# Macaron layer on one core: feed-forward openings and the passage into attention reordered

**Profiler page.** One profiled execution on the slowest core, in us unless ns is written; L12 is line 12 of the kernel. 1 busy time (PEld: TensorE's weight loads), 2 busy tenths in 40 slices (PEclk: granted clock), 3 DMA queues, 4 the chain that ended last, 5 costly groups with the idle time before them and its releaser, 6 DMA issues. The chain is left out here.

```text
span 732.9 us, 11791 instructions
## 1 busy us (share of the span) xinstructions
PE 661.1 (90%) x3882; PEld 564.6 (77%) x3882; DVE 482.9 (66%) x1289; ACT 394.7 (54%) x884; POOL 290.7 (40%) x259
## 2 busy tenths in 40 slices
PE   9789967799899999989989999998998998969990
PEld 5578844578788889879879888987987987768870
DVE  6644457746857757776785775776778677854444
ACT  4444423565747647566674774765657554345430
POOL 1265264474334325436434432443643000066325
PEclk9799997899999999999999999999999999989995
DMA  8856541233303033031230312303113000856724
GB/s 310 330 140 148 110 145 36 57 87 72 71 32 72 8 94 72 1 101 23 52 101 1 73 28 73 73 1 101 42 33 72 1 1 30 317 178 174 132 94 143
DMA packets 36747, 66.50 MB, mean 91 GB/s; under 512 B 5904, under 2 KB 17040, under 8 KB 36560
## 3 DMA queue, kind: packets, MB, share of 16 engines
q1 hardware_dynamic: 32176, 53.42, 24.8%
q0 software_dynamic: 4512, 12.33, 8.2%
HBM read 37.68 MB, written 11.27 MB: 67 GB/s over the span
## 5 line engine op out<-in xcount | busy, mean ns | idle before, releaser
L1392 ACT ACTIVATE at_probs<-at_S,at_low 128x128 f32<-128x128 f32 (+7 forms) x128 | 95.2, 744 | 43.4 <-DVE at_low L1523 43.2
L1534 DVE TENSOR_TENSOR at_pt<-at_TR,at_pt 128x512 fp32r<-128x512 f32 (+1 forms) x192 | 100.5, 551 | 21.7 <-ACT at_pt L1401 19.3
L1523 DVE CUSTOM_DVE_ANT_0 at_S<-at_S,st_mask 128x128 f32<-128x128 f32 (+7 forms) x128 | 96.3, 752 | 5.3 <-PE at_S L1635 5.0
L1401 ACT ACTIVATE at_pt<-at_TR 128x512 fp32r<-128x512 f32 (+1 forms) x192 | 86.9, 489 | 23.6 <-PE at_TR L1666 23.0
L1666 PE MATMUL at_TR<-all_consts,at_probs 128*128 128x128 f32 x576 | 84.4, 274 | 13.4 <-DVE at_pt L1534 8.5
L585 POOL DMA_INDIRECT f_rows<-xn_dram,f_sources x62 | 59.4, 958 | 74.0 <-DVE f_sources L797 44.2
L1666 PEld LDWEIGHTS at_TR<-all_consts,at_probs 128*128 128x128 f32 x576 | 66.7, 140 | 22.5 <-issue 16.7
L211 POOL TENSOR_TENSOR st_rot<-st_rot,st_cs 128x512 f32<-128x512 f32 x15 | 19.3, 1286 | 158.8 <-ACT st_x L1415 149.2
L1633 PE MATMUL at_S<-all_qk 128*128 128x512 f32 (+1 forms) x192 | 72.7, 379 | 2.7 <-issue 1.5
L1351 POOL TENSOR_TENSOR st_rot<-st_rot 128x512 f32<-128x512 f32 x28 | 35.5, 1289 | 80.2 <-ACT st_rot L1434 80.2
L1635 PE MATMUL at_S<-all_qk 128*128 128x512 f32 (+1 forms) x192 | 67.1, 349 | 0.0
(11 more groups left out here) (233 smaller groups left out, 1738.3 us busy)
## 6 DMA issues: line engine op xcount, KB each, us to landing
all_qk<-st_rot SPq DMA_DIRECT2D x120, 128.0 KB, 2.4
un_w_routed<-in_w_ffn SPq DMA_DIRECT2D x16, 768.0 KB, 11.2
y_dram<-f_rows SPq DMA_DIRECT2D x30, 256.0 KB, 2.5
st_raw_qk<-in_w_qk SPq DMA_DIRECT2D x9, 512.0 KB, 3.6
st_raw_vo<-in_w_v SPq DMA_DIRECT2D x8, 256.0 KB, 3.0
st_raw_vo<-in_w_o SPq DMA_DIRECT2D x8, 256.0 KB, 3.0
f_w_raw<-in_w_ffn SPq DMA_DIRECT2D x4, 384.0 KB, 4.5
xn_dram<-f_rows SPq DMA_DIRECT2D x3, 512.0 KB, 7.8
```

The lines of the kernel that those rows point to most:

```text
L1392: act.activation(probs_of(i, n), scores_of(i, n), ACT.Exp, bias=low[:, i % 4:i % 4 + 1], scale=-1.0, accum_out=total[:, i % 4:i % 4 + 1]). ...
L1401: act.activation(pt_cells(HI, i // QT, kt0, n, i % QT), TR[:, (BATCH[i] + c) % 2, 0:n, :], ACT.Copy)\
L1523: dve.tensor_tensor_reduce(scores_of(i, n), scores_of(i, n), mask[:, N - n:N], 1.0, 3.0e38, ALU.add, ALU.min, low[:, i % 4:i % 4 + 1]).the ...
L1534: dve.tensor_tensor(pt_cells(LO, i // QT, kt0, n, i % QT), TR[:, (BATCH[i] + c) % 2, 0:n, :], pt_cells(HI, i // QT, kt0, n, i % QT).bitcas ...
```

**Timings so far.**

| what | us |
|---|---|
| time, median of 3 runs (734.73 to 736.84) | 735.81 |
| the profiled execution: its own time | 734.61 |
| its span | 732.9 |
| TensorE busy in the span | 661.1 (90%) |
| VectorE busy | 482.9 (66%) |
| ScalarE busy | 394.7 (54%) |
| GpSimd busy | 290.7 (40%) |
| first feed-forward phase: first gather issued, first hidden transpose | 29.69, 41.98 |
| attention begins on TensorE | 136.10 |
| second feed-forward phase begins on VectorE | 623.04 |
| second phase: first hidden transpose | 655.69 |

**Task.**

```python
x = x + 0.5 * ffn(layernorm(x))
x = x + attn(layernorm(x))
x = x + 0.5 * ffn(layernorm(x))

def ffn(flat):
    logits = flat @ router_w.T
    scores = softmax(logits)
    _, topk_idx = top_k(logits + router_bias, 2)
    combine = the two scores of topk_idx, divided by their sum
    for e in range(16):
        h = silu(flat @ Wu[e]) * (flat @ Wg[e])
        out = out + combine[:, e:e + 1] * (h @ Wd[e])
    return out + silu(flat @ Su) * (flat @ Sg) @ Sd

def attn(x):           # 16 heads, head values 128 wide
    qs, ks = x @ wq_sem, x @ wk_sem                  # S columns, 64 per head
    qg, kg = rope(x @ wq_geo), rope(x @ wk_geo)      # X columns, 64 per head
    v = x @ wv
    scores = g * (qs @ ks.T) / 8 + (1 - g) * (qg @ kg.T) / 8     # g = sigmoid(gate), causal
    return (softmax(scores) @ v) @ wo
```

**Modification.** In `ffn_phase`: the head has 14 fillers in place of 20, and one of the later groups of three goes, with its wait for the variances. TensorE loads 6 weight addresses, does the second down projection of the shared expert, and loads the other 25 addresses by fives between the first blocks. VectorE makes the gather's indices ahead of `passed`, and takes the combine weights (and the gates) in steps inside the loop of blocks. In the first phase's end, X and S of the first half are projected after tile 3, the values after tiles 5 and 6, and S of the second half there too, no longer in attention; GpSimd rotates as soon as X is read, and not after the last combine; VectorE's rotation and the first move of rotated rows are done before attention. At the end of attention, the low part of the last output is taken ahead of the scaling of four tiles, and the last output projection ahead of their transposes.

```diff
-BUSY_HEAD, BUSY_STATS, BUSY_ROUTE, BUSY_TAIL, BUSY_HALF = 20, 3, 7, 5, 12
+BUSY_HEAD, BUSY_STATS, BUSY_ROUTE, BUSY_TAIL, BUSY_HALF = 14, 3, 7, 5, 12
+FIRST_REGS, MORE_REGS = 6, 5
...
+    def project_values(self, pe, c, out):
+        for j in range(2):
+            t = 2 * c + j
+            for k in range(KD):
+                cols = slice(t * P, (t + 1) * P)
+                hi, lo = (self.wv[:, part, k * 2 * DV:(k + 1) * 2 * DV] for part in (HI, LO))
+                here = out[:, j * 2 * DV:(j + 1) * 2 * DV]
+                pe.matmul(here, self.norm.xh[:, k, cols], hi, start=(k == 0), stop=False)
+                pe.matmul(here, self.norm.xh[:, k, cols], lo, start=False, stop=False)
+                last = pe.matmul(here, self.norm.xl[:, k, cols], hi, start=False, stop=(k == KD - 1))
         last.then_inc(self.m_ready, 1)
...
                 start.next_loads(sp)
+                start.geo_move(sp, 0, 0)
...
             if start is not None:
-                pool.wait_ge(x_updated, NT)
                 start.rope(pool, 0)
+                for which in range(2):
+                    start.geo_low(pool, 0, which)
...
                     start.norm.tile_root(act, t)
-                    if t == 5:
-                        for which in range(2):
-                            start.geo_out(act, 0, which, chunk_bank(("X", 0, which)))
+                    if t in (4, 5):
+                        start.geo_out(act, 0, t - 4, chunk_bank(("X", 0, t - 4)))
+                    if t == 6:
+                        start.sem_high(act, 0, 0, chunk_bank(("S", 0, 0)))
                 act.activation(start.warm[:], start.s_sem[:, 0:1], ACT.Exp)
-                start.sem_high(act, 0, 0, chunk_bank(("S", 0, 0)))
...
                     start.geo_out(act, 1, which, chunk_bank(("X", 1, which)))
+                start.geo_high(act, 0, 1)
+                for is_k in range(2):
+                    start.sem_high(act, is_k, 1, chunk_bank(("S", is_k, 1)))
...
             product(0)
+            dve.wait_ge(inverse_ready, 1)
+            dve.tensor_copy(sources[:], inverse[:, 0:NB]).then_inc(sources_ready, 1)
             step(dve.tensor_tensor(passed[:], ends[0:1, 1:NE + 1].unsqueeze(1).broadcast_to([1, NB, NE]),
                                    block_iota[0:1, :].unsqueeze(2).broadcast_to([1, NB, NE]), ALU.is_le))
-            dve.wait_ge(inverse_ready, 1)
-            dve.tensor_copy(sources[:], inverse[:, 0:NB]).then_inc(sources_ready, 1)
...
             add_shared(0)
-            dve.wait_ge(exp_ready, 1)
-            (the combine weights in five steps, and start.gates(dve))
...
                     result_out(i - 1)
+                if i == 3:
+                    dve.wait_ge(exp_ready, 1)
+                    for k in range(TOPK):
+                        last = dve.tensor_tensor(placed[:, k, :, :], pick[:, k, :, :], prob[:], ALU.mult)
+                    step(last)
+                if i == 5:
+                    step(dve.tensor_reduce(picked[:], placed[:], X, ALU.add))
+                if i == 7:
+                    step(dve.tensor_tensor(ksum[:], picked[:, 0, :], picked[:, 1, :], ALU.add))
+                    step(dve.reciprocal(ksum[:], ksum[:]))
+                if i == 9:
+                    for k in range(TOPK):
+                        last = dve.scalar_tensor_tensor(cw[:, k, :], picked[:, k, :], 0.5, ksum[:], ALU.mult, ALU.mult)
+                    step(last)
+                if i == 11 and start is not None:
+                    start.gates(dve)
...
                     dve.wait_ge(shared_added, 4)
+                    if start is not None:
+                        for b in range(KD):
+                            start.norm.low(dve, b)
...
-                    if t == 4:
-                        for b in range(KD):
-                            start.norm.low(dve, b)
             if start is not None:
                 start.norm.tile_scaled(dve, NT - 1)
+                dve.wait_ge(start.gate_ready, 1)
+                start.sem_low(dve, 0, 0, chunk_bank(("S", 0, 0)))
                 for b in range(KD, 2 * KD):
                     start.norm.low(dve, b)
-                dve.wait_ge(start.gate_ready, 1)
-                for is_k in range(2):
-                    start.sem_low(dve, is_k, 0, chunk_bank(("S", is_k, 0)))
+                start.sem_low(dve, 1, 0, chunk_bank(("S", 1, 0)))
+                start.rope(dve, 1)
...
                 pe.wait_ge(norm.stats_done, NT)
-                keep_busy(7, BUSY_STATS)
-                pe.wait_ge(norm.veps_ready, 1)
                 keep_busy(7, BUSY_STATS)
...
-            pe.load(w_regs, w_at[0:1, 0:NB])
-            w_of = [pe.snap(r, min_val=0, max_val=(NE - 1) * WCOLS) for r in w_regs]
+            pe.load(w_regs[0:FIRST_REGS], w_at[0:1, 0:FIRST_REGS])
+            w_of = [pe.snap(r, min_val=0, max_val=(NE - 1) * WCOLS) for r in w_regs[0:FIRST_REGS]]
+            project_down(1)
             pe.wait_ge(prod_done, 2)
+
+            def more_registers():
+                lo = len(w_of)
+                hi = min(lo + MORE_REGS, NB)
+                pe.load(w_regs[lo:hi], w_at[0:1, lo:hi])
+                w_of.extend(pe.snap(r, min_val=0, max_val=(NE - 1) * WCOLS) for r in w_regs[lo:hi])
...
                     tokens_in(i + 2)
-                if i == -2:
-                    project_down(1)
                 if 0 <= i + 1 < NB:
                     up_gate_block(i + 1)
+                if i >= 0 and len(w_of) < NB:
+                    more_registers()
...
                     start.norm.turn(pe, t)
-                    if t < 4:
+                    if t < 2:
                         keep_busy(3, BUSY_TAIL)
-                    if t == 4:
+                    if t == 3:
+                        keep_busy(3, BUSY_TAIL)
                         pe.wait_ge(start.wqk_lo, 1)
+                        pe.wait_ge(start.wv_lo, 1)
                         pe.wait_ge(start.norm.xlo_ready, KD)
-                        start.project(pe, ("X", 0, 0), chunk_bank(("X", 0, 0)))
-                        start.project(pe, ("X", 0, 1), chunk_bank(("X", 0, 1)))
-                    if t == 5:
+                        for task in PRO_CHUNKS[0:2]:
+                            start.project(pe, task, chunk_bank(task))
                         pe.wait_ge(shared_added, 4)
-                        for is_k in range(2):
-                            start.project(pe, ("S", is_k, 0), chunk_bank(("S", is_k, 0)))
+                        for task in PRO_CHUNKS[2:4]:
+                            start.project(pe, task, chunk_bank(task))
+                    if t in (5, 6):
+                        start.project_values(pe, t - 5, chunk_bank(("V", t - 5)))
                 pe.wait_ge(start.norm.xlo_ready, 2 * KD)
-                start.project(pe, ("X", 1, 0), chunk_bank(("X", 1, 0)))
-                start.project(pe, ("X", 1, 1), chunk_bank(("X", 1, 1)))
+                for task in PRO_CHUNKS[6:8]:
+                    start.project(pe, task, chunk_bank(task))
+                pe.wait_ge(start.x_read, 2)
+                for task in PRO_CHUNKS[8:10]:
+                    start.project(pe, task, chunk_bank(task))
...
-PRO_CHUNKS = [("X", 0, 0), ("X", 0, 1), ("S", 0, 0), ("S", 1, 0), ("X", 1, 0), ("X", 1, 1), ("S", 0, 1), ("S", 1, 1),
-              ("V", 0), ("V", 1)]
+PRO_CHUNKS = [("X", 0, 0), ("X", 0, 1), ("S", 0, 0), ("S", 1, 0), ("V", 0), ("V", 1),
+              ("X", 1, 0), ("X", 1, 1), ("S", 0, 1), ("S", 1, 1)]
...
             after.half_variance(dve, 0)
+            dve.wait_ge(ot_hi, 4 * GROUPS)
+            dve.tensor_tensor(ot[:, LO, :], S[:, 0, :], ot[:, HI, :].bitcast(F32), ALU.subtract)\
+               .then_inc(m_read, 1)
             for half in range(2):
                 dve.wait_ge(geo_moved[half], MOVES * GROUPS)
             after.half_scaled(dve, 0)
-            (the low part of ot, as above)
...
+            for c in range(2):
+                project_out(1, c, n + 2, (END_BANK + 1 + c) % 2, (False, n + c))
             for t in range(4):
                 after.turn(pe, t)
-            (the two project_out, as above)
```

More of the change, by code:

```diff
@@ L268, in __init__ @@
         self.warm = a.sb("warm", [P, 1])
+        self.places = None
         self.wqk_hi = a.sem("wqk_hi")
@@ L288, in project @@
             last = pe.matmul(out, lo, self.norm.xh[:, k, cols], start=False, stop=(k == KD - 1))
+        last.then_inc(self.m_ready, 1)
+    def project_values(self, pe, c, out):
[8 more added lines that the diff above has]
+                last = pe.matmul(here, self.norm.xl[:, k, cols], hi, start=False, stop=(k == KD - 1))
         last.then_inc(self.m_ready, 1)
@@ L517, in chunk_bank @@
             return bank[:, PRO_BANKS[t], :]
+        if start is not None:
+            start.places = {t: chunk_bank(t) for t in PRO_CHUNKS}
         def UG(n, which):
@@ L1102 @@
 O_SPLIT, W_SPLIT = (0, 3), (1, 4)
```

(48 more changed lines are left out.)

**After the run.** The kernel now needs 0.58% less time.

The changed kernel takes 732.32 us, median of 7 runs (730.25 to 736.43), against 735.81 before: a ratio of 0.9942, 95% interval 0.9921 to 0.9964. It is faster, by 3.5 us, where 9.2 had been forecast; the forecast range ended at 731.5. The profiled execution took 736.43 us, with a span of 734.7; it is the slowest of the seven, so its span is no measure of the change. What can be read from it is single stretches.

A forecast was written before the change was run, and what follows sets the result against it. TensorE was taken to bound the kernel (661.1 of 732.9 us busy), with gains only where it waits. Terms 2.7 + 3 + 0.8 + 2.5 + 0.2 = 9.2 us off 735.8; predicted 726.8 us, range 722.5 to 731.5.

The forecast's parts named there:

- the size of the loads: Second opening: blocks at the low clock and 25 register loads between blocks, together estimated to cost 1 us.
- The second opening, its start: Second phase's routed experts: projection under the gather, first hidden transpose near 652, not 655.69; net gain 2.7 us.
- The first opening: Start of the routed experts in the first feed-forward phase, which has the gates too: gain 3 us.
- The passage: First feed-forward phase into attention: earlier rotation, values and half the moves bring the first score about 2.5 us earlier.
- The end of attention: End of attention: gain only 0.2 us, since VectorE's work there is only permuted.
- The head: Head of the kernel: fewer fillers gain 0.8 us.
- The way to a slower kernel: Sparse TensorE: four blocks per opening at half clock, 13 us in all, plus loads, passage no shorter: 741 us; slower: 0.03.

The follow-up runs named there:

- a second kernel without them: Changed kernel with the old passage into attention put back and without the loads of the other 25 weight addresses: 726.67 us, ratio 0.9869.
- Freeing the first score of its own two waits: Changed kernel with both moves of the first half's rotated rows before the boundary and VectorE's first minimum before the values' low part: 731.43 us, ratio 0.9940.

**Why the prediction was wrong in size.**

**The main cause.** The direction was right. The kernel fell short of the forecast because the loads of 25 weight addresses, which the change puts between the first blocks of routed experts, hold TensorE there and take back most of what the earlier start of these blocks brought. TensorE transposes the hidden rows of each block once; the hidden transposes are counted here. From the first to the seventh hidden transpose the changed kernel takes 11.1 and 10.9 us in the first phase and 11.8 in the second (two traces). With the loads taken out (the blocks from the seventh on use the first six addresses again) and all else kept, it takes 9.33 in both phases, and 9.33 again in a second kernel without them. So they cost 1.6 to 1.8 and 2.5 us, 4.0 to 4.2 together. In both traces of the changed kernel the first blocks of the first phase ran in part at half clock; in the kernel with the head's fillers put back, where they ran at full clock, the same stretch took 11.9 us, and the loads cost 2.6. In time, taking them out gave 2.5 us (ratio 0.9937 to 0.9903), and 6.7 us with the old passage into attention (0.9960 to 0.9869); the mean is 4.6. Each of these ratios is known to about 1.5 to 2 us, so the 2.5 alone would not be clear of noise; the 6.7 is. Without the loads the change is worth 7.1 us with the new passage and 9.6 with the old one.

Where the 3.5 us that were gained come from is only in part shown. With the loads in, the seventh hidden transpose of the second phase comes 1.1 us nearer to the phase's beginning (42.1 us to 41.0); in the first phase it comes no nearer to the first gather. The rest lies in stretches that differ from one execution to the next. The mean granted clock was 0.961 to 0.971 in the executions of the changed kernel and 0.952 to 0.961 in those of the kernel before; how much of the gain goes with the clock, no run here shows.

**The step that failed: the size of the loads.** The forecast set blocks at the low clock and the loads together at 1 us in the second opening, from no row that priced a load, and gave the first opening only as a net 3 us. The loads alone take 2.5 us in the second opening, about 0.1 us each. Before, all 31 loads stood in one batch in front of the first gathered block, inside TensorE's wait for the gather (timeline of TensorE before, both phases):

```profile
34.62 0.66 PE L989 MATMUL f_bank<-all_consts,f_rows 128*128 128x128 f32 x2 [3.34 <-DMA f_rows<-xn_dram,f_sources]
...
649.12 0.66 PE L989 MATMUL f_bank<-all_consts,f_rows 128*128 128x128 f32 x2 [2.93 <-DMA f_rows<-xn_dram,f_sources]
```

In the second phase the rows had landed at 648.52, with 0.60 us of "issue" behind them, so a little of the batch may have shown there too. Moving a cost out of a wait into the stream of a busy engine made it visible.

**The second opening, its start: right.** The forecast put the shared expert's down projection under the gather's latency and took the combine arithmetic out of the way; the first hidden transpose was to come near 652 instead of 655.69, 3.7 us earlier. Measured from the first gather it comes 2.9 us earlier (11.39 to 8.45), and the gather itself 0.5 us earlier in its phase (21.26 to 20.74 us behind the phase's beginning), 3.4 together. Behind the loads, the seventh transpose is only 0.6 us nearer to the gather (20.84 to 20.22).

**The first opening: forecast 3 us, measured nothing or less.** From the first gather to the seventh hidden transpose it took 21.75 us before, and 22.8 and 22.3 in two traces after. The loads take 1.6 to 1.8 of it. Most of the rest is the clock. These are windows from the first block's transposes to its hidden transpose (columns: PE, PEld, DVE, ACT, POOL busy; PEclk, DMA share, GB/s), for the two traces of the changed kernel, then with the head's fillers put back, then without the loads:

```profile
37.25:43.05 5.80, 5.05 (x15) 3.73 (x15) 1.58 (x3) 2.48 (x6) 4.36 (x5) 0.50 0.39 103
35.13:39.94 4.81, 4.34 (x15) 3.37 (x16) 0.36 (x2) 1.77 (x6) 3.73 (x4) 0.65 0.42 105
34.69:38.50 3.81, 2.75 (x14) 2.02 (x15) 1.18 (x3) 2.33 (x6) 2.90 (x4) 1.00 0.44 104
35.42:38.58 3.16, 2.67 (x14) 2.13 (x15) 0.35 (x2) 1.74 (x6) 2.36 (x3) 1.00 0.48 109
```

In the changed kernel the first hidden transpose comes 11.6 and 11.4 us behind the gather, against 12.3 before; in the two kernels at full clock there it comes 9.75 and 9.70 behind it (10.45 in a third, the old passage without the loads). So the half clock took 1.6 to 1.9 us. Whether the fewer fillers bring it about is not shown: of six traces with fewer fillers, two were at full clock there. At full clock and without the loads the seventh hidden transpose came 19.0 us behind the gather, 2.7 nearer than before: the 3 us of the forecast were nearly there to be had.

A smaller part is a chain that the forecast passed over. The timeline of ScalarE after, ahead of the first block:

```profile
35.47 1.04 ACT L391 ACTIVATE st_wqk<-st_raw_qk 128x1024 fp32r<-128x1024 f32 x1
36.41 0.61 ACT L393 ACTIVATE st_wv<-st_raw_vo 128x512 fp32r<-128x512 f32 x1
37.04 1.28 ACT L666 ACT_TABLE_LOAD   x1
38.34 0.20 ACT L666 ACTIVATE f_warm<-f_bias_b 128x1 f32<-128x1 f32 x1
38.45 0.64 ACT L672 ACTIVATE f_xt<-f_bank 128x256 f32<-128x256 f32 x2
```

The high parts of attention's weights and a table load stand on ScalarE in front of the first block's copy (`f_xt`). It comes 7.0 us behind the first gather, 6.3 before, and 7.0 as well in the two kernels above at full clock; in the third, at 10.45, it comes 7.8 us behind.

**The passage: forecast 2.5 us, not settled.** The forecast let the first score of attention come 2.5 us earlier, through an earlier rotation on GpSimd. The rotation came 4 to 8 us earlier behind the first gather of results, but the first score did not: it came 50.25, 47.4 and 48.2 us behind that gather in three kernels with the old passage, and 50.0, 47.1, 48.9 and 49.6 in four with the new one. In time, with the old passage put back the kernel was 1.7 us slower by the ratios; with the old passage and no loads, 2.5 us faster than the new passage without loads. The two contradict each other and are both near the width of their intervals. To attention's fourth minimum, from the same gather, the kernels with the old passage took 55.5, 52.2 and 53.4 us, those with the new one 54.3, 51.4, 53.1 and 53.9: 0.5 us less in the mean. The granted clock in this stretch lies between 0.81 and 0.90 and hides an effect of that size; at 0.90, the highest, the old passage took 52.2 and the new one 51.4. Freeing the first score of its own two waits gave nothing (731.43 us against 731.38), so these waits are not what limits the passage; what does is open.

**The end of attention: forecast 0.2 us less, measured 0.4 more.** From the end of the last value products to the second phase's beginning it takes 5.07 us before and 5.45 to 5.47 in the changed kernel. The forecast looked at VectorE alone, whose work is only permuted. With the output projection in front of the transposes, ScalarE's copies come last. The last rows of ScalarE and of VectorE before:

```profile
619.83 1.09 ACT L196 ACTIVATE all_xh<-at_S 128x512 fp32r<-128x512 f32 x2 [1.22 <-PE at_S L189]
```

```profile
621.83 0.87 DVE L1544 SCALAR_TENSOR_TENSOR all_x<-at_M,at_inv,all_x 128x256 f32<-128x256 f32 x2
```

and after, with the first row of the next phase:

```profile
624.23 1.08 ACT L197 ACTIVATE all_xh<-at_S 128x512 fp32r<-128x512 f32 x2 [3.40 <-PE at_S L190]
```

```profile
625.65 0.06 DVE L722 MEMSET f_ends<- 128x1 f32 x1 [1.03 <-PEq L1233]
```

The copies end at 625.31 after, and the next phase begins 0.34 us behind them; before, they ended at 620.92, with VectorE still adding until 622.7.

**The head: forecast 0.8 us, not resolved.** Fewer filler matmuls were to start the first phase's transposes earlier. Putting the fillers back gave 733.23 us, ratio 0.9944, which can't be told from the changed kernel's 0.9937 and 0.9942.

**The way to a slower kernel** that the forecast named, four blocks of each opening at half clock, did not come about in the second opening: the granted clock was 1.00 over the blocks. In the first one it did in part: the clock was 0.50, the lower of its two levels (1.2 GHz), from 36 to 42 in the slowest execution, and 0.56 and 0.59 from 36 to 40 in the faster trace, at the 1.6 to 1.9 us given above.

**What to carry to other kernels.**

Price every instruction that is moved, register loads too, at the place where it goes: what is free under a wait costs its whole time in the stream of the bounding engine. Before a wait is freed, look for the next one on every engine that feeds the same instruction; here a copy behind a table load, a clearing of a buffer and a pair of copies each took back a gain or a part of one. Where executions of one kernel differ by more than the effect, compare single stretches over several traces, and ask each question in two settings.

**What the runs showed of the hardware.**

- Register loads on TensorE show in no row, only as waits called "issue" and as spacing: five between two blocks made a period of 1.63 us into up to 2.5 (663.15 less 660.70).
- Executions of one kernel differ with the granted clock: the changed kernel had spans of 727.5 us at a mean clock of 0.971 and 734.7 at 0.962, and with the fillers back it took from 729.79 us at 0.971 to 736.3 at 0.961. Which stretches fall to half clock changes from one execution to the next, which is why differences below 2 us were settled in no timing here.
- VectorE's combine took three times as long while GpSimd rotated (timeline of VectorE after; the rotation starts at 118.54):

```profile
118.08 0.48 DVE L886 SCALAR_TENSOR_TENSOR all_x<-f_rows,f_cw,all_x 128x256 f32<-128x256 f32 x1
118.60 1.52 DVE L889 SCALAR_TENSOR_TENSOR all_x<-f_rows,f_cw,all_x 128x256 f32<-128x256 f32 x1
```

The Trainium skill, "SBUF — State Buffer", section "SBUF: two separate sides", says that VectorE with two SBUF inputs and GpSimd reading SBUF take a shared pair of ports in turn, each for a whole instruction. The trace agrees: 1.52 us is the combine's own 0.48 and most of one rotation step of 1.30. So releasing GpSimd's rotation from its wait for the last combine also slowed three steps of the last combines by about 1 us each; with the old passage put back every one took 0.48 again.
